# A recurrent mixer on one core: all four channel blocks turned through DRAM, the copies shared by ScalarE and GpSimd

## What was changed

The turning by TensorE stays only for the first two groups. From tile 8 on all four blocks go through DRAM. Of each tile's four blocks GpSimd copies one in the odd slots and two in the even slots, and ScalarE the other three or two. The four instructions that make the row factors on GpSimd come at three places of the slot. Normalisation runs one tile further ahead (10 for 9), the row statistics too (12 for 11). rhs is loaded into xT, the buffer of the turned blocks, and its magnitudes are taken by ScalarE and folded by three maxima, where one strided reduction on VectorE was. The mix and decay vectors are loaded by ScalarE's queue. The order of the prologue is changed accordingly.

```diff
-    split_rows = nc.dram_tensor("split_rows", [2 * GT, 2 * P, 3 * P], I16, kind="Internal").ap()
+    split_rows = nc.dram_tensor("split_rows", [2 * GT, 2 * P, 4 * P], I16, kind="Internal").ap()
-        halves = sb("halves", [P, 2 * GT, 2, 3, P], I16)
-        xT = sb("xT", [P, 2, 3, GTOK])
+        halves = sb("halves", [P, 2 * GT, 2, 4, P], I16)
+        xT = sb("xT", [P, 2, 4, GTOK])
-        rhs_in = sb("rhs_in", [P, HC, H])
+        rhs_in = xT[:, 0, :, :]
...
-            return (r + ahead) % GT in block_place and not (isinstance(u, int) and u + ahead < 2 * GT - 1)
+            return not (isinstance(u, int) and u + ahead < 2 * GT)
...
+        def row_bits(r, first, last):
+            bits = xn[:, (r + 10) % (2 * GT), 0:H].bitcast(I16).rearrange("p (k f h) -> p h k f", f=P, h=2)
+            return bits[:, :, first:last, :]
...
-                bits = xn[:, t, 0:H].bitcast(I16).rearrange("p (k o f h) -> p o h k f", o=2, f=P, h=2)
-                act.copy(halves[:, t, :, 0:2, :], bits[:, 1, :, :, :]).then_inc(odd_split, 1)
+            def split_upper(u, r):
+                first = 1 if r % 2 == 1 else 2
+                wait(act, xn_done, u + 11)
+                wait(act, split_stored[(r + 10) % GT], groups(u, r, 10) * 16 - 32)
+                act.copy(row_halves(r, first, HC), row_bits(r, first, HC)).then_inc(act_split, 1)
...
-                pool.tensor_copy(halves[:, t, :, 2:3, :], bits[:, 0, :, 1:2, :]).then_inc(even_split, 1)
+            def split_lower(u, r):
+                first = 1 if r % 2 == 1 else 2
+                pool.tensor_copy(row_halves(r, 0, first), row_bits(r, 0, first)).then_inc(pool_split, 1)
...
                 if live(u, 5):
                     lower_r(u, r)
+                if live(u, 12) and (r + 12) % 2 == 1:
+                    row_variances(u, r)
                 for v, q in split_tiles(u, r):
-                    split_even(v, q)
+                    split_lower(v, q)
+                if live(u, 12) and (r + 12) % 2 == 1:
+                    row_roots(u, r)
                 if live(u, 0) and not ending(u):
                     wait(pool, prod_done, u + 1)
                     pool.tensor_tensor(x_sb[:, r % RING, :], x_sb[:, r % RING, :], sf[:, r % 2, :], ALU.add).then_inc(out_done, 1)
-                if live(u, 11) and (r + 11) % 2 == 1:
-                    row_factors(u, r)
+                if live(u, 12) and (r + 12) % 2 == 1:
+                    row_shifts(u, r)
```

More of the change, by code:

```diff
@@ L133, in mixer_kernel @@
         wv_in = state[:, :, 2 * GTOK + 1:3 * GTOK + 1]
-        rhs_in = sb("rhs_in", [P, HC, H])
+        rhs_in = xT[:, 0, :, :]
         woT = state[:, :, 3 * GTOK + 1:S + 1]
+        rhs_abs = gate[:, 0:HC, :]
         colmax = sb("colmax", [P, HC])
@@ L191, in each_slot @@
         def each_slot(eng, slot):
-            for u in (-1, 0, 1):
+            for u in range(-1, 3):
                 slot(u, u)
             with eng.Fori(0, B - 1) as b:
-                for r in range(2, SEQ + 2):
+                for r in range(3, SEQ + 3):
                     slot(b * SEQ + r, r)
-            for u in range((B - 1) * SEQ + 2, NT):
+            for u in range((B - 1) * SEQ + 3, NT):
                 slot(u, u)
@@ L229, in pairs, with row_halves @@
             return (u + ahead) // 2 if isinstance(u, int) else (u - r) // 2 + (r + ahead) // 2
-        block_place = {c: k for k, c in enumerate((1, 3, 2))}
         def by_dma(u, r, ahead):
-            return (r + ahead) % GT in block_place and not (isinstance(u, int) and u + ahead < 2 * GT - 1)
+            return not (isinstance(u, int) and u + ahead < 2 * GT)
         def turned(u, r):
             if by_dma(u, r, 5):
-                return xT[:, ((r + 5) // GT) % 2, block_place[(r + 5) % GT], :]
+                return xT[:, ((r + 5) // GT) % 2, (r + 5) % GT, :]
             return XT_ps[(r + 5) % 2][:, :]
         def split_tiles(u, r):
-            if isinstance(u, int) and u < 1:
-                return [of(t, 9) for t in (range(GT, 2 * GT) if u == -1 else range(2 * GT, 9 + 1))]
-            return [(u, r)] if live(u, 9) else []
+            if isinstance(u, int) and u < 0:
+                return [of(t, 10) for t in range(2 * GT, 10)]
+            return [(u, r)] if live(u, 10) else []
+        def row_bits(r, first, last):
+            bits = xn[:, (r + 10) % (2 * GT), 0:H].bitcast(I16).rearrange("p (k f h) -> p h k f", f=P, h=2)
+            return bits[:, :, first:last, :]
+        def row_halves(r, first, last):
+            return halves[:, (r + 10) % (2 * GT), :, first:last, :]
         def wait(eng, semaphore, value):
@@ L268, in store_halves @@
             def store_halves(t):
[L269 to L272, removed]
+                g = t // GT
+                sp.wait_ge(act_split, t - 2 * GT + 1)
+                sp.wait_ge(pool_split, t - 2 * GT + 1)
+                if g >= 4:
+                    sp.wait_ge(xT_turned[g % 2], 64 * ((g - 2) // 2))
                 sp.dma_start(split_rows[t % (2 * GT), :, :].rearrange("(p h) f -> p h f", h=2),
@@ L277, in turn_halves @@
                 g = t // GT
-                sp.wait_ge(split_stored[t % GT], 16 * g)
-                if g > 2:
+                sp.wait_ge(split_stored[t % GT], 16 * (g - 1))
+                if g == 2:
+                    sp.wait_ge(wq_ready, 1)
+                if g >= 4:
                     sp.wait_ge(scan_done, (g - 1) * GT)
@@ L284, in fill @@
             def fill():
[L285 to L289, removed]
+                for t in range(0, 4):
                     load_x(t)
@@ L305, in slot @@
                 for v, _ in split_tiles(u - 1, r - 1) if u > -1 else []:
-                    turn_halves(v + 9)
+                    turn_halves(v + 10)
                 if live(u, 15):
@@ L313, in slot @@
                 for v, _ in split_tiles(u, r):
-                    store_halves(v + 9)
+                    store_halves(v + 10)
                 if live(u, 4):
@@ L364, in turn_maxima @@
             def turn_maxima():
-                pe.wait_ge(rhs_folded, 1)
+                pe.wait_ge(rhs_folded, 3)
                 for c in range(HC):
@@ L372, in fill @@
                 pe.transpose(F_ps[:, 0:3 * HC], mixrows[:, :], ident[0:3 * HC, 0:3 * HC]).then_inc(mix_turned, 1)
+                turn_chunk(*of(0, 6))
                 pe.wait_ge(wo_loaded, 16)
                 turn(wo_in, 0, wo_banks, wo_turned)
-                turn_chunk(*of(0, 6))
                 turn(wo_in, 1, wo_banks, wo_turned)
+                turn_chunk(*of(1, 6))
                 turn(wo_in, 2, wo_banks, wo_turned)
-                turn_chunk(*of(1, 6))
+                pe.wait_ge(mix_copied, 1)
+                turn(wo_in, 3, wo_banks, wo_turned)
+                turn_chunk(*of(2, 6))
                 pe.wait_ge(wr_loaded, 16)
@@ L404, in fill @@
                 spread(R_ps, colinv).then_inc(inverse_spread, 1)
+                pe.wait_ge(wr_ready, 2)
+                turn(wr_in, 3, wr_banks, wr_turned)
                 pe.wait_ge(wvo_ready, 1)
@@ L408, in fill @@
                 multiply_wvo(3)
+                turn_chunk(*of(4, 6))
                 pe.wait_ge(colscale_ready, 1)
@@ L469, in _, with load_vectors @@
         def _(act):
+            def load_vectors():
+                for k, vector in enumerate((mix_v, mix_r, time_decay)):
+                    act.dma_start(mixrows[k * HC:(k + 1) * HC, :], vector.rearrange("(c p) -> c p", p=P)).then_inc(mix_loaded, 16)
             def tables():
@@ L500, in mix_x_r @@
                     odd = ((r + 5) // GT) % 2
-                    wait(act, xT_turned[odd], (groups(u, r, 5) - odd) * 32 + 64 * odd)
-                elif not isinstance(u, int) or u > 1:
-                    wait(act, xT_done, groups(u, r, 5) + GT + 2)
+                    wait(act, xT_turned[odd], (groups(u, r, 5) - odd) * 32)
                 else:
@@ L530, in normalise @@
             def normalise(u, r):
[L531 to L532 removed]
+                j, g, ring = (r + 10) % GT, ((r + 10) // GT) % 2, (r + 10) % RING
+                wait(act, rstd_done, pairs(u, r, 10) + 1)
                 act.activation(xn[:, g * GT + j, 0:H], x_sb[:, ring, :], ACT.Identity, bias=nmr[:, g, j:j + 1],
@@ L547, in row_scales, with rhs_magnitudes @@
                                    scale=1.0 / INT8_MAX).then_inc(lscale_done, 1)
[L549 to L552, removed]
-                bits = xn[:, t, 0:H].bitcast(I16).rearrange("p (k o f h) -> p o h k f", o=2, f=P, h=2)
-                act.copy(halves[:, t, :, 0:2, :], bits[:, 1, :, :, :]).then_inc(odd_split, 1)
+            def rhs_magnitudes():
+                act.wait_ge(rhs_loaded, 16)
+                act.wait_ge(wo_turned, HC)
+                act.wait_ge(sums_ready, 1)
+                act.activation(rhs_abs, rhs_in[:, :, :], ACT.Abs).then_inc(rhs_positive, 1)
+            def split_upper(u, r):
[3 more added lines that the diff above has]
```

(171 more changed lines are left out.)

16 lines of the change are left out of this document (3 added, 13 removed).

## The program it belongs to

```python
xn = layernorm(x)                                  # over the 512 channels
d = exp(-exp(time_decay))
prev[t] = state before token t;  state = xn[t] + state * d     # per channel, along the sequence
v = (xn * mix_v + prev * (1 - mix_v)) @ Wv.T
r = sigmoid((xn * mix_r + prev * (1 - mix_r)) @ Wr.T)
s = r * (v @ Wo.T)
q = round(xn / row_scale);  w = round(rhs / column_scale)      # int8 range
g = silu((q @ w) * row_scale * column_scale)
out = x + s * g
```

## The kernel as it stood

| what | value |
|---|---|
| median of 3 runs | 841.83 us (840.31 to 842.15) |
| the profiled execution, and its span | 840.75 us, 838.5 us |
| PE, DVE, ACT, POOL busy over the span | 97%, 92%, 91%, 90% |
| the same from 410 to 515 us, in us of 105 | 104.58, 100.20, 100.00, 99.40 |
| granted TensorE clock | 1.00 |
| DMA engines' mean busy share, 410 to 515 us | 0.63 |
| chain of waits, by engine | POOL 39%, ACT 29%, issue 16%, PE 4%, DMA 4% |
| waits of ACT for nmr from POOL, 200 to 728 us | 23.6 us in 42 times |
| waits of PE for the sigmoid of R_ps on ACT, same stretch | 7.3 us in 21 times |
| busy in the first 40 us: PE, DVE, ACT, POOL | 25.09, 34.04, 29.07, 15.65 us |
| median from issue to landing: store of the halves, their transposing DMA | 1.9 us, 3.0 us |

### Its profile

One profiled execution on the slowest core, in us unless ns is written; L12 is line 12 of the kernel. 1 busy time (PEld: TensorE's weight loads), 2 busy tenths in 40 slices (PEclk: granted clock), 3 DMA queues, 4 the chain that ended last, 5 costly groups with the idle time before them and its releaser, 6 DMA issues.

```text
span 838.5 us, 14732 instructions
## 1 busy us (share of the span) xinstructions
PE 813.8 (97%) x3761; PEld 381.8 (46%) x3825; DVE 773.8 (92%) x1256; ACT 763.1 (91%) x1363; POOL 753.4 (90%) x904
## 2 busy tenths in 40 slices
PE   4899999999999999999999999999999999999998
PEld 3444444444444444444444444444444444444444
DVE  7988999999999999999999999999999999999873
ACT  7788999999999999999999999999999999999872
POOL 2578999999999999999999999999999999999885
PEclk9999999999999999999999999999999999999999
DMA  9248766666666666666666666666666666665521
GB/s 321 69 127 194 163 177 164 171 175 165 167 180 170 165 171 177 164 170 178 165 166 172 177 167 169 178 161 172 177 166 167 179 167 168 167 178 123 133 64 63
DMA packets 225858, 137.18 MB, mean 164 GB/s; under 512 B 175004, under 2 KB 191144, under 8 KB 225832
## 3 DMA queue, kind: packets, MB, share of 16 engines
q1 hardware_dynamic: 225832, 136.90, 60.8%
HBM read 37.75 MB, written 57.93 MB: 114 GB/s over the span
## 4 chain that ended last, share of the span: by engine, by line
POOL 39%; ACT 29%; issue 16%; PE 4%; DMA 4%; DVE 3%; SPq 3%; POOLq 1%; ACTq 1%; DVEq 0%
POOL gate L943 9%; POOL gate L947 9%; POOL x_sb L954 8%; POOL rstd L928 5%; ACT gate L559 4%; ACT xn L533 4%; ACT gate L563 4%; ACT y L540 4%; ACT W L507 4%; POOL halves L937 3%; ACT W L512 3%; ACT v_hi L523 2%; ACT halves L554 2%; DMA xT<-split_rows 1%; POOL nmr L932 1%
## 5 line engine op out<-in xcount | busy, mean ns | idle before, releaser
L420 PE MATMUL R_ps<-wr_hi,r_hi 128*128 128x512 f16 x512 | 194.4, 380 | 2.9 <-ACT gate L563 2.9
L421 PE MATMUL R_ps<-wr_lo,r_hi 128*128 128x512 f16 x512 | 194.0, 379 | 0.0
L422 PE MATMUL R_ps<-wr_hi,r_lo 128*128 128x512 f16 x512 | 194.0, 379 | 0.0
L420 PE MATMUL VO_ps<-wvo_hi,v_hi 128*128 128x512 f16 x512 | 193.6, 378 | 0.0
L421 PE MATMUL VO_ps<-wvo_lo,v_hi 128*128 128x512 f16 x512 | 193.6, 378 | 0.0
L422 PE MATMUL VO_ps<-wvo_hi,v_lo 128*128 128x512 f16 x512 | 193.6, 378 | 0.0
L943 POOL TENSOR_TENSOR gate<-gate 128x512 f32<-128x512 f32 x127 | 161.6, 1272 | 22.1 <-ACT gate L559 14.8
L947 POOL TENSOR_TENSOR gate<-gate 128x512 f32<-128x512 f32 x127 | 161.8, 1274 | 18.2
L954 POOL TENSOR_TENSOR x_sb<-x_sb,gate 128x512 f32<-128x512 f32 x127 | 161.7, 1273 | 0.3
L911 POOL TENSOR_TENSOR r_lo<-r,r_hi 128x512 f16<-128x512 f32 x128 | 149.2, 1165 | 9.9 <-ACT r_hi L517 9.9
L533 ACT ACTIVATE xn<-x_sb,nmr,rstd 128x512 f32<-128x512 f32 x128 | 104.3, 816 | 35.5 <-POOL nmr L932 35.5
(11 more groups left out here) (127 smaller groups left out, 1281.7 us busy)
## 6 DMA issues: line engine op xcount, KB each, us to landing
x_sb<-in_L_attn_x_dram SPq DMA_DIRECT2D x128, 256.0 KB, 2.7
out_dram<-x_sb SPq DMA_DIRECT2D x127, 256.0 KB, 2.3
split_rows<-halves SPq DMA_DIRECT2D x124, 192.0 KB, 1.9
yT<-y SPq DMA_TRANSPOSE x128, 2.4
xT<-split_rows SPq DMA_TRANSPOSE x124, 3.0
gate<-in_L_attn_Wo_dram SPq DMA_DIRECT2D x1, 1024.0 KB, 6.5
state<-in_L_attn_Wv_dram SPq DMA_DIRECT2D x1, 1024.0 KB, 9.1
gate<-in_L_attn_Wr_dram SPq DMA_DIRECT2D x1, 1024.0 KB, 11.3
```

The costliest lines, as they stand in the source:

```text
L420: pe.matmul(bank[:, out], hi[:, g, c, cols], w_hi[:, c, out], start=(c == 0), stop=False)
L421: pe.matmul(bank[:, out], hi[:, g, c, cols], w_lo[:, c, out], start=False, stop=False)
L422: last = pe.matmul(bank[:, out], lo[:, g, c, cols], w_hi[:, c, out], start=False, stop=(c == HC - 1))
```

## Timing with the edit

Run time went down by 0.91%.

The kernel went from 842.12 us (median of 6 runs, 840.31 to 843.87) to 834.09 us (median of 6, 832.62 to 837.95). The ratio is 0.9909, with a 95% interval of 0.9886 to 0.9933: 0.9% or 8.0 us faster, clear of the scatter but under 2%. Forecast was 835.

A forecast was written before the change was run, and what follows sets the result against it. TensorE bounds the steady part at 6.15 us a tile; after the change GpSimd does, near 6.11. About 0.05 us over 120 tiles is 6 us, plus 1 us of prologue: 841.8 less 7 is 835 us, range 826 to 847.

The forecast's parts named there:

- TensorE's floor of 6.04 us a tile: Steady part: 28 matmul starts fill 6.04 us a tile; removing the transposes gains at most 0.11 us a tile, 13 us.
- ScalarE 0.11 us a tile more for its copy: Steady part: ScalarE's copy grows from 512 to 640 elements on the mean, about 0.11 us more, to near 6.0.
- GpSimd's copy 0.15 to 0.2 us more: Steady part: GpSimd's copy grows from 256 elements (397 ns) to 384 on the mean, adding 0.15 to 0.2 us a tile.
- The row factors: Steady part, GpSimd: spreading them hides perhaps 0.1 us a tile, since idle time stands before them.
- GpSimd takes over at 6.11: Steady part: GpSimd, tied to ScalarE by gate products, becomes the bound near 6.11 us a tile, returning over half of 0.11.
- The way to 850 us: Transposing DMA lands nearer 4.0 than 3.0 us, ScalarE waits 0.5 us in 30 groups: near 850 us; slower had 0.25.
- A prologue 1 us shorter: Prologue, VectorE busiest: it loses a strided reduction and gets one more normalisation, 1 us gained.

## Afterwards

### Why the prediction was right, and which of its steps were not

Forecast were 835 us, from 826 to 847; measured were 834.09. In the steady part a tile of 128 tokens went from 6.149 to 6.094 us, 0.055 less, where 0.05 was forecast. The main cause of the gain is that TensorE, which filled the steady part, lost four float32 transposes in each group of four tiles: with them alone put back into the changed kernel, their result unused, the time rose from 834.09 to 839.85 us. The gain needs the spread row factors on GpSimd as well: with these alone put back into one block it took 842.52.

- **TensorE's floor of 6.04 us a tile, at most 13 us to gain.** Right: three of four tiles take 6.04 after the change, and with GpSimd's copy made lighter the tile took 6.051 and the kernel 827.5 us. In the trace seven starts take 1.51 us, 216 ns each, at a granted clock of 1.00. The Trainium skill, "TensorE: Matmul & The Clock Gate", in the section on the back-to-back issue gap, has two figures for 512 columns: 518 cycles at 2.4 GHz, an estimate of 216 ns, for an isolated matmul, and some 131 ns for a sustained stream of weight loads and matmuls. This is such a stream and runs at 216 ns, so the trace does not agree with the second; the measurement decides.
- **ScalarE 0.11 us a tile more for its copy.** The number was right, 0.106, but its reason was not: at the rate of the old copy, 625 ns for 512 elements, 128 more would be 0.16. 256 more took 212 ns, 0.83 ns each, so part of the old copy's time is fixed.
- **GpSimd's copy 0.15 to 0.2 us more.** Too much: 0.109. A copy of 256 elements took 401 ns and one of 512 took 611, so half of the price of the small one is fixed, where the forecast took it nearly in proportion.
- **The row factors, four short dependent instructions on GpSimd, hide about 0.1 us a tile when spread over the slot.** Right, and it decides the case: 1.47 us for two tiles in one block, 1.23 spread, 0.12 a tile. With them put back into one block the kernel took 842.5 us, no gain at all. So GpSimd's work stayed at 12.13 us for two tiles, as the kernel before needs it (12.32 less a gap of 0.19): the bigger copy and the spread factors cancel.
- **GpSimd takes over at 6.11 and gives back more than half of the 0.11.** The sum was right, 0.05 given back, its make-up was not, so that it came out is in part luck. GpSimd needs 6.07, which alone gives back 0.03: its need was put 0.04 too high, and late landings were left out. The other part came from the landings of the transposing DMA, which the prediction had only as the way to a slower kernel. With the DMA cut to three of four blocks, the engines' work unchanged, the kernel took 828.6 us. ScalarE's small waits of 0.07 to 0.35 us for the transposing DMA reach GpSimd by the sigmoid, in 17 slots and 2.6 us from 200 to 728 us, and GpSimd, at 12.13 us against TensorE's 12.09 for two tiles, can't make them up. The two losses don't add: above TensorE's floor stand some 6.4 us (126 tiles of 0.051 us over 6.043), and taking away either one wins most of it by the medians, 6.6 us by the lighter GpSimd, about 1 of them ahead of the steady part, and 5.5 by the smaller DMA. How they share it can't be told more exactly; the profiled executions differ by 3.2 us for the smaller DMA, the medians by 5.5.
- **The way to 850 us: a landing that grows from 3.0 towards 4.0 us, ScalarE waiting 0.5 us in each group, and GpSimd at 6.2 us a tile.** The landing grew to 3.3, and that of the store from 1.9 to 2.2; from 200 to 728 us ScalarE waited at most 0.35 us at a time, and GpSimd needs 6.07. A third more bytes cost little: the Trainium skill, "DMA: Bandwidth & Descriptors", in the section on the anatomy of one DMA, puts a fixed 2.0 us before bytes over 436 GB/s, fitted on DMAs issued by GpSimd, and an estimate from it is 0.15 us more for 64 KB more. The traces have 0.3 us on another queue, twice that but small as well.
- **A prologue 1 us shorter.** Wrong: GpSimd's addition that makes the output of tile 0 starts at 58.9 us, for 58.7 before. The 0.2 us are no difference, as the same prologue took 58.6 to 59.1 us in three other executions, but the 1 us is not there. The strided reduction of 3.72 us on VectorE did go, for maxima of 0.68, 1.11 and 0.68 us and 1.91 us of magnitudes on ScalarE, but the rest took the time back. TensorE waited 6.7 us for a normalised tile where it had waited 5.0 for Wo, and started the weight product 0.4 us later (21.65 for 21.23); what weighs most was not separated.

### What to carry to other kernels

When two engines are within 1% of one another, as TensorE with 6.04 us a tile and GpSimd with 6.07 here, count for each what its work needs for one period without any wait; the shares of the page, 97% and 91%, don't show it. The gain from relieving the first is capped by the second, and an engine without slack passes every late landing on. Spreading a chain of short dependent instructions between long independent ones hides their latencies, here 0.12 us a tile, as much as the removed matmuls were worth.

### What the runs showed beyond that

TensorE's granted clock fell for about 3 us in the prologue of the changed kernel. Stretches of it (us; busy us and instructions of PE, PEld, DVE, ACT and POOL; granted clock; DMA):

```profile
18.00:20.00 2.00, 0.35 (x4) 0.16 (x2) 2.00 (x3) 2.00 (x3) 0.00 (x0) 1.00 1.05 388
...
22.00:24.00 2.00, 2.00 (x3) 0.67 (x2) 1.83 (x10) 2.00 (x3) 0.93 (x3) 0.50 0.86 312
24.00:26.00 2.00, 2.00 (x6) 0.83 (x5) 2.00 (x5) 1.69 (x4) 1.33 (x2) 0.92 0.09 36
```

After a stretch in which it was busy 0.35 of 2 us, it was granted 0.50, the lower level of 1.2 GHz, and the float32 matmuls of the weight product started 0.86 us apart for 0.43 at full clock. That the pause was the cause is not shown.

The kernel before was no better off there, though the view gives it 1.00 throughout. Its float32 transposes tell the clock by their length, four of them:

```profile
18.67 1.06 PE L355 MATMUL XT<-ident,xn 128*128 128x128 f32 x4
...
25.31 0.60 PE L340 MATMUL R_ps<-ident,gate 128*128 128x128 f32 x4
```

All of them up to 21 us started 0.21 us apart, from 25 us on 0.11, and its weight product began with starts 0.85 and 0.64 us apart before it came to 0.43. So TensorE ran at the lower level up to about 22.5 us in the kernel before. In the changed kernel it did so up to about 17.5 us and again from 21 to 24 us. The first stretch of a trace can thus be slow where the view says 1.00, and the spacing of equal instructions shows it.

The fall costs nothing that the runs can show. Of 19 executions of the kernel before 15 have a mean granted clock of 0.997 or 0.998, as the changed kernel's profiled execution has (0.998). The three with 1.000 took 841.0, 841.2 and 843.3 us, for a median of 841.35 of all; the one of the changed kernel with 1.000 took 833.4, for 834.1.
